# A graph layer's output stage: the order of refills and stores, with each block's store in two halves

## The diff under test

Three things differ. The refills come one for each block up to block 14, then at an even pace up to block 84. From block 55 on, the stores fall behind the blocks, by one block more every six blocks and at most by six; those left are issued after the loop. And each block's store is two DMAs of 256 KB, one for each half block, each issued once `added` has reached its half. A store's semaphore then counts 32 for a block.

```diff
-LAG = 2
+EAGER = 14
+HELD = 6
...
-            late = 0
+            def store(m):
+                new = (max(0, m * ROWS - (NODES - ROWS))) // RPP
+                for k in range(2):
+                    half = slice(k * CHUNK, (k + 1) * CHUNK)
+                    sp.wait_ge(added, 2 * m + k + 1)
+                    sp.dma_start(block_rows(out, m)[new:P, half], x_sb[m % XSLOTS][new:P, half]).then_inc(stored[m % XSLOTS], 16)
+
+            def refills(m):
+                eager = max(0, min(m, EAGER) - 1)
+                return min(LATE, eager + max(0, m - EAGER) * (LATE - EAGER + 1) // (XSLOTS + LATE - EAGER - 14))
+
+            late, sent = 0, 0
             for m in range(BLOCKS):
                 if m + ASLOTS < BLOCKS:
                     sp.wait_ge(z2_ps, 2 * m + 2)
                     load_agg(m + ASLOTS, m % ASLOTS)
-                sp.wait_ge(added, 2 * m + 2)
-                new = (max(0, m * ROWS - (NODES - ROWS))) // RPP
-                sp.dma_start(block_rows(out, m)[new:P, :], x_sb[m % XSLOTS][new:P, :]).then_inc(stored[m % XSLOTS], 16)
-                while late < min(LATE, max(0, m - LAG) * LATE // (XSLOTS + LATE - 12)):
-                    sp.wait_ge(stored[late % XSLOTS], 16 * (late // XSLOTS + 1))
+                while sent <= m - min(HELD, max(0, m - BLOCKS // 2) // 6):
+                    store(sent)
+                    sent += 1
+                while late < refills(m):
+                    sp.wait_ge(stored[late % XSLOTS], 32 * (late // XSLOTS + 1))
                     load_x(late + XSLOTS, late % XSLOTS)
                     late += 1
+            assert late == LATE
+            for m in range(sent, BLOCKS):
+                store(m)
             for k in range(XSLOTS):
-                sp.wait_ge(stored[k], 16 * ((BLOCKS - 1 - k) // XSLOTS + 1))
+                sp.wait_ge(stored[k], 32 * ((BLOCKS - 1 - k) // XSLOTS + 1))
```

## The program it belongs to

```python
h = jnp.maximum(_layernorm(x, axis=-1), 0.0)
Wij = (ssp(f_ij @ W_f1 + b_f1) @ W_f2 + b_f2) * rcut_ij[:, None]
agg = jax.ops.segment_sum((h @ W_in2f)[idx_j] * Wij, idx_i, num_segments=n_atoms)
out = ssp(agg @ W_o1 + b_o1) @ W_o2 + b_o2
return x + out
```

## Where the time went without the edit

| what | before |
|---|---|
| median of 3 runs | 959.78 us (959.16 to 959.99) |
| the profiled execution | 960.1 us, span 958.3 us |
| DMA moved | 247.60 MB, mean 258 GB/s |
| PE / DVE / ACT / POOL busy | 73% / 62% / 53% / 75% |
| granted TensorE clock, mean | 0.928 |

### One profiled run, no edit

One profiled execution on the slowest core, in us unless ns is written; L12 is line 12 of the kernel. 1 busy time (PEld: TensorE's weight loads), 2 busy tenths in 40 slices (PEclk: granted clock), 3 DMA queues, 4 the chain that ended last, 5 costly groups with the idle time before them and its releaser, 6 DMA issues.

```text
span 958.3 us, 17465 instructions
## 1 busy us (share of the span) xinstructions
PE 697.2 (73%) x5290; PEld 630.9 (66%) x5338; DVE 595.0 (62%) x1929; ACT 503.7 (53%) x981; POOL 721.7 (75%) x502
## 2 busy tenths in 40 slices
PE   0068999589799799799997000089888788888876
PEld 0057888578678688688886000089777777787776
DVE  4266787377577577677664000069777777777776
ACT  0045555446455455455563000089777777777775
POOL 6777777777888888888778788799999844444442
PEclk9999999889999899899999555589999999999999
DMA  5987789988345454445795954599999999999996
GB/s 159 373 324 266 268 296 340 408 314 313 73 62 64 58 68 68 59 58 69 189 249 90 330 79 58 77 345 399 418 419 419 420 419 419 419 420 420 419 420 266
DMA packets 94275, 247.60 MB, mean 258 GB/s; under 512 B 12908, under 2 KB 40639, under 8 KB 87956
## 3 DMA queue, kind: packets, MB, share of 16 engines
q1 hardware_dynamic: 59732, 221.44, 59.3%
q0 software_dynamic: 34496, 25.72, 18.7%
HBM read 131.32 MB, written 115.79 MB: 258 GB/s over the span
## 4 chain that ended last, share of the span: by engine, by line
PE 28%; DMA 24%; POOL 22%; issue 12%; ACT 7%; DVE 4%; SPq 1%; ACTq 1%; DVEq 0%; POOLq 0%
DMA agg_in_sb<-agg 22%; POOL rows_io L369 14%; PE bank L515 10%; POOL agg L381 8%; PE bank L564 4%; PE bank L552 4%; PE bank L507 3%; PE bank L623 3%; ACT work_sb L438 3%; DMA agg<-rows_io,agg_idx 2%; ACT work_sb L412 2%; ACT work_sb L416 2%; PE ps_mask L515 1%; PE bank L541 1%; ACT act L483 1%
## 5 line engine op out<-in xcount | busy, mean ns | idle before, releaser
L381 POOL DMA_INDIRECT agg<-rows_io,agg_idx x196 | 304.6, 1554 | 64.5 <-issue 56.5
L849 DVE SCALAR_TENSOR_TENSOR act<-act,bank 128x512 f32<-128x512 f32 x196 | 134.8, 688 | 182.9 <-ACT act L483 177.6
L623 PE MATMUL bank<-ident,agg_in_sb 128*128 128x128 f32 x784 | 122.1, 280 | 154.1 <-DMA agg_in_sb<-agg 154.1
L369 POOL DMA_INDIRECT rows_io<-in_x_dram,dst_idx x196 | 185.7, 948 | 61.8 <-issue 59.4
L478 ACT ACTIVATE act<-bank,ln 128x512 f32<-128x512 f32 x196 | 134.9, 688 | 173.8 <-PE bank L623 169.7
L623 PEld LDWEIGHTS bank<-ident,agg_in_sb 128*128 128x128 f32 x784 | 90.6, 143 | 165.3 <-issue 106.6
L392 POOL TENSOR_TENSOR rows_io<-rows_io,bo_rows 128x1024 f32<-128x1024 f32 x64 | 149.6, 2377 | 62.0 <-DMA rows_io<-in_x_dram 60.1
L515 PE MATMUL bank<-wo,act 128*128 128x128 f32 x1176 | 155.6, 275 | 0.6 <-DVE act L849 0.6
L515 PEld LDWEIGHTS bank<-wo,act 128*128 128x128 f32 x1176 | 142.9, 192 | 1.3 <-DVE act L849 0.8
L483 ACT ACTIVATE act<-act,half 128x512 f32<-128x512 f32 x196 | 139.5, 712 | 0.0
L541 PE MATMUL bank<-work_sb 128*128 128x512 f32 (+3 forms) x392 | 116.7, 441 | 0.4 <-DVE work_sb L802 0.4
(11 more groups left out here) (99 smaller groups left out, 1076.1 us busy)
## 6 DMA issues: line engine op xcount, KB each, us to landing
agg<-agg_in_sb SPq DMA_DIRECT2D x49, 1024.0 KB
agg_in_sb<-agg SPq DMA_DIRECT2D x98, 512.0 KB, 14.7
rows_io<-in_x_dram SPq DMA_DIRECT2D x64, 512.0 KB, 13.9
out_dram<-rows_io SPq DMA_DIRECT2D x64, 512.0 KB, 13.7
edge_sb<-src_padded SPq DMA_DIRECT2D x49, 256.0 KB, 3.6
edge_sb<-in_x_dram SPq DMA_DIRECT2D x21, 512.0 KB, 14.0
out_dram<-edge_sb SPq DMA_DIRECT2D x20, 512.0 KB, 13.0
work_sb<-in_x_dram SPq DMA_DIRECT2D x10, 512.0 KB, 14.9
```

Source lines behind the costliest of these rows:

```text
L369: gp.indirect_dma_start(rows_io[:, t * D : (t + 1) * D], None, x[:, :], bass.IndirectOffsetOnAxis(dst_idx[:, t : t + 1], 0)).then_inc(gath ...
L381: gp.indirect_dma_start(agg[:, :], bass.IndirectOffsetOnAxis(agg_idx[:, t : t + 1], 0), rows_io[:, t * D : (t + 1) * D], None, compute_op= ...
L623: tr = pe.transpose(ps_z2[u % RING][:, j * P : (j + 1) * P], agg_in_sb[:, slot, at : at + D], ident[:, :])
L849: dve.scalar_tensor_tensor(act2[k][:, :], act2[k][:, :], LOG_CAP, ps_z2[k][:, :], ALU.min, ALU.max).then_inc(act2_sb, 1)
```

## Expected

The prediction took the output stage to be bound by transfers at 419 GB/s. From 959.8 us it took off 10 (3 at the opening, 7 at the end) and added 1 for smaller packets: 951 us, range 945 to 958.

## Measured

The edit hardly moved the run time (+0.24%).

The changed kernel took 961.16 us in the median of 11 runs (960.35 to 963.61), beside 959.8 us for the kernel before on the same chip. The ratio is 1.0024, with a 95% interval of 1.0015 to 1.0033: slower by 0.24%, where 951 us had been forecast. The profiled execution took 960.98 us, span 959.2 us, and its mean granted TensorE clock is 0.921.

The account below looks back on a forecast made before the run.

Parts of the forecast that it names:

- What bounds the stage: Output stage between its opening and last blocks: bound by transfers, 419 GB/s with every DMA engine busy, while PE has gaps.
- The idle DMA time at the end can be won: End of the output stage: held-back stores fill the queues behind the last loads, winning 7 us of 9.4 us.
- The early refills fill the opening, 3 us: Opening of the output stage: early refills fill the second window and a little of the first, winning 3 us.
- The packets of 2 KB cost 1 to 2 us: Output-stage stores: 784 more packets per DMA engine, each 2 KB one 1 to 2 ns over half a 4 KB one.
- The last store starts sooner and is shorter: End of the kernel: halves let the last store start half a block sooner and be half as long, within the 7 us.
- The strongest way to the other side: Output-stage stores: 2 KB packets carry some 8 ns each over their share, 12.5 us, ending near 962 us; slower had chance 0.09.

## Looking back

### Why the prediction was wrong

The forecast was 951 us, 10 us less for the order of the transfers and 1 us more for the halves. Measured were 961.16 us, 1.0024 of before. With the new order of refills and held-back stores, but each store as one DMA again, the kernel took 958.48 us (0.9983 of before); with the stores in halves in the old order 960.93 us (1.0013). So the order brought 1.2 to 1.6 us instead of 10, because one of the 16 DMA engines runs late and sets the end, and the halves on top of it cost 2.7 to 3.9 us instead of 1.

**What bounds the stage: right.** The middle of the output stage is bound by transfers: every kernel whose stores go in 4 KB packets moved 419 or 420 GB/s there, while TensorE had gaps.

**The idle DMA time at the end can be won: wrong, and this is the main cause.** The prediction took the missing bandwidth after 930 us, 9.4 us at 419 GB/s, as time in which more stores could run, and booked 7 us. The GB/s of a window are a mean over 16 engines, and one of them is late in every run. In the kernel before, it completed its part of block 89's store at 945.0 us, 6.2 us after the 8th engine, and worked without a pause until about 954; the stretch that looked idle was the others' wait for it and for the computation. With stores held back the computation ended 7 us sooner (946.8 for 954.0), and of the last store the 8th engine was through 6.9 us sooner (949.8 for 956.7), which is the 7 us that had been booked. All but one were through by 951.2 us, but the late one ended at 954.9, against 957.0 in the kernel before. That is 2 us for the end, and 1.2 us in the timed medians (1.6 by the ratio). When two late blocks were stored in pieces of 49, 49 and 30 partitions, which put 16 more packets on some engines, the time from block 89 to block 96 on the late engine grew by 2.8 us, and the span of the kernel by 3.2 us, though the 8th engine finished its last store 5.6 us before the late one. The end follows the latest engine, not the mean. That relieving this engine would shorten the kernel was not shown, and why it runs late stays open.

**The early refills fill the opening, 3 us: wrong.** The two first windows moved 295 and 381 GB/s, for 292 and 378 before. The refills begin 5 us earlier (640.4 for 645.7), but the 640 to 660 window had a DMA share of 0.99 already in the kernel before. The DMA engines were not idle there: the 4 KB packets took 181 ns in the mean between 636 and 652 us, and 159 ns in the middle of the stage. Slow packets had been read as missing ones. The 620 to 640 window did have idle DMA time, and kept it (share 0.83 for 0.81). With the new refills alone, and no store held back, the kernel took 959.84 us, 1.0002 of before.

**The packets of 2 KB cost 1 to 2 us: the mechanism right, the size too small.** A 2 KB packet takes 84 ns where a 4 KB one takes 159, and in a row they start 80 ns instead of 155 apart; with a second completion packet it is 44 ns for each block and engine, 4.3 us over 98 blocks, in a stage that moved 414 to 415 GB/s instead of 419. With two DMAs for each store but 4 KB packets, the middle ran at 419 GB/s again. The prediction's own term comes out too small as well: 98 x 16 = 1,568 packets of 2 KB for each engine at 1 to 2 ns are 1.6 to 3.1 us, not 1 to 2, and the completion packet was not in it. Of the 4.3 us, 1.2 us reached the end in the old order, and 2.7 us in the new one by the medians (961.16 for 958.48; 3.9 us by the two ratios). The late engine pays less than the others: between 848 and 893 us its lag grows by 1.2 or 1.3% of the time with halves, by 1.5 to 1.9% with 4 KB packets. Compared with the kernel with the new order and whole stores, the last store was complete 3.9 us later on the 8th engine and 2.6 us later on the last. The Trainium skill (DMA: Bandwidth & Descriptors, Why small descriptors are slow) gives a fixed overhead for each packet; the trace agrees: 5 ns more for the two 2 KB packets than for the one of 4 KB.

**The last store starts sooner and is shorter: nothing of it reached the end.** The last half was issued 4 us sooner than the last store of the kernel before, as the computation was over sooner, but was complete only about 7 us after its issue, at 957.6 us for 957.0, since the late engine had the stores ahead of it still to do. With halves in the old order the last store was complete at 957.5 us.

**The strongest way to the other side** was named, 2 KB packets that carry several ns each and an end near 962 us. The time came out there, but not for this reason: a 2 KB packet cost 2.7 ns over its share (44 ns over 16 packets, completion packet included) rather than 8, and the rest was the gain that didn't come.

### What to carry to other kernels

Before booking a DMA-idle stretch as time to be won, look at when each engine completes its part of the transfers there: if one engine is still working through its queue, that engine sets the end, and GB/s and the mean share don't show it. A low GB/s at a DMA share near 1 is not idle time either, but slow packets. In a stage that is bound by transfers, don't halve a transfer's contiguous run to start it sooner: 2 KB instead of 4 KB runs on 38% of the stage's bytes cost 1.2% of the rate, and in neither order did the earlier start show in the time.

### What the runs showed of the hardware

- One DMA engine ran behind the others in every run, on two chips. Between 830 and 930 us its lag on the 8th engine grew by 2.1 to 2.3% of the time with 4 KB packets everywhere, in a stream of 419 GB/s, and by 1.5 to 1.9% between 848 and 893 us. Between the first and the last completion of one load of `agg` there were up to 7.7 us. At the end, when the others had stopped, it completed its part of a 512 KB store every 1.24 us, at the pace that the others had had.
- In every trace the lag also jumped, by 0.3 to 1 us, at a load that was complete 1 to 3 us after an 8 KB packet of the instruction queue had started: at 918.5 to 920.5 us in the five kernels with whole stores (packet at 917.2 to 919.1), at 843.9 to 847.6 us in the three with two DMAs a store (packet at 842.6 to 844.4). The packet itself took 0.31 us. Between 848 and 893 us, where the lag grew steadily, no such packet ran, and the packets at 894.6 to 899.7 us left no jump.
- Back to back, a 4 KB packet takes 155 ns of an engine and two of 2 KB take 160; a completion packet takes 6.
- Between 636 and 652 us, near the opening of the stage, the same 4 KB packets took 176 to 200 ns in the mean, and 192 ns between 944 and 952 us, when stores split by partitions were alone in flight. What slows them was not tried.
- A SyncE that waited 10.6 us for a store to land (648.17 to 658.76 in the chain of the changed kernel) cost nothing that the DMA rate shows (372, 413 and 410 GB/s in the three windows of 4 us from 648 us on, at a share of 1.03):

```profile
648.17 10.59 DMA out_dram<-rows_io
```
